# A graph layer on eight cores: LayerNorm by pairs of tiles, the message bias on VectorE, and the first difference ahead of the tap sums

## The chip, the cores and the metric

The kernel runs on the eight NeuronCores of one Trainium2 chip. Each core takes 4 of the 32 graphs and no core talks to another. The metric is the device time of the slowest core in microseconds. A core has five engines with queues of their own: TensorE (PE: matmuls, with its weight loads shown as PEld), VectorE (DVE), ScalarE (ACT), GpSimd (POOL) and SyncE (SP, here only for transfers). Each engine runs its instructions in program order; between engines there are only semaphores, which an instruction counts up when it is done and another engine waits on.

## What is computed

Every graph has 256 nodes of 128 features. The reference, cut to what matters:

```python
h = relu(layernorm(x))                          # per node, over the 128 features
# branch 1: two convolutions along the nodes
c = relu(bn1(conv1(h)))                         # width 1
x_conv = relu(bn2(conv2(c)) + h)                # width 17, padding 8
# branch 2: message passing
s = h @ w_se.T + b_se                           # 3 coordinates
A = exp(-|s_i - s_j|^2) * adj
msg = relu(h @ w_msg.T + b_msg)
x_nmp = A @ msg
# GRU cell on [x_conv, x_nmp] with state h
gi = [x_conv, x_nmp] @ w_ih.T + b_ih ;  gh = h @ w_hh.T + b_hh
r, z = sigmoid(gi_r + gh_r), sigmoid(gi_z + gh_z)
out = x + (1 - z) * tanh(gi_n + r * gh_n) + z * h
```

## The kernel before

A core holds 1024 tokens (4 graphs of 256) in 8 tiles of 128 tokens. The tiles are grouped in two ways: in pairs (`GROUP = 2`, which are the transfers of x), and in halves (`HALF = 512` tokens, 4 tiles, the even and odd nodes of all graphs). Everything is written by hand, with one list of instructions for each engine; the order in the list is the order of the work.

**Front.** x comes in four transfers of two tiles, 0 and 2 from SP's queue, 1 and 3 from ACT's. DVE makes the statistics of all 8 tiles (`norm_stats`, L351, two tiles a call; `norm_moments`, L357, four tiles a call, which gives variance and minus mean). POOL raises the variance to the power -1/2 (L212 to L215, four tiles at once). Normalizing is shared: DVE does tiles 0, 1, 4, 5 and 6 (`norm_apply`, L367, one operation), ACT does tiles 2, 3 and 7 (`centre` and `scaled`, two operations each). PE transposes four tiles into one PSUM bank (`transpose_x`, L603), ACT evacuates the 512 columns with the Relu (`h_evac`, L241). The result is `h`, features on the partitions. PE then runs conv1 by halves, the messages (`messages(q, j)`, L621: lot q of tiles, from half j of `h`) and the space products (`space_points`, L630).

The message bias lies along the free axis there, so PE adds it: `message_bias` (L617) multiplies a matrix of ones with `brow_parts`, in which DVE has put the bias as a high and a low part in two rows (L441 to L446), and the message products add to that in PSUM. ACT then evacuates with a Relu (L258).

**Warm-up.** While PE has nothing to do, it multiplies `ones` with itself (`warm`, L599): 13 times at the start, then 1, 1 and 2 times after the statistics, the variance and the reciprocal deviation.

**Middle.** The convolution of width 17 is done by a fast algorithm: sums of taps (`tap_sum`, L383) times differences of the four phases of `c1` (`dif0` L473, `dif_ab`, `pair_ab`, `dif_cd`, `pair_cd`). The first group of products (`pair_out(0, ...)` and `own_out(0)`, L697 to L704) is in fp32, the others are in parts: every factor is split in a rounded high part (made by ACT) and a low part (made by DVE, `low`, L380), and three products stand for one. So DVE has a long list: from L469 to L515 the tap sums, differences and low parts, from L553 the sums of the results (`p_sum`), `wg_lo`, `base_sum`, four `affinity` products (the exponential of ACT times the mask), and for both halves `own_sum`, `pair_sum`, `content_lo`, `aggregate_lo`.

**End.** PE multiplies the gate weights with the parts of `h`, of the content `xc` and of the aggregate `agg`. The first gate group waits for `xcl_done` 1 (L750), the first product with the aggregate for `agl_done` 2 (L753), which DVE gives with its last `aggregate_lo`. Behind that come the tanh functions, the last DVE operations and three output transfers.

SP's queue issues x (0, 2), `first_sb` (the weights of conv1, of the messages and space products, and the vectors), `w2_raw`, `wg_raw`, then waits for `w2_raw` (L190) and issues `mask` and `res`.

Of the kernel before, what the change touches and what calls it, by code (L numbers as in the profile page):

```python
# [4 lines left out]
P = 128  # L5
# [27 lines left out]
WARM_UP, WARM_STATS, WARM_VAR, WARM_RSTD = 13, 1, 1, 2  # L33
# [14 lines left out]
def gnn_layer(nc, x_tok, x_chan, mask_t, first, bias_rows, w2, wg, out):  # L48
# [3 lines left out]
    with ctx:  # L52
# [3 lines left out]
        def sem(name):  # L56
# [5 lines left out]

        brow, brow_hi, brow_low_row = sb("brow", [P, P]), sb("brow_hi", [P, P], f32r), sb("brow_low_row", [P, P])
        brow_parts, ones_r = sb("brow_parts", [P, P], f32r), sb("ones_r", [P, P], f32r)
# [37 lines left out]
        B_TRANS, B_CONV1, B_MSG, B_SE, B_WARM = (0, 1), (2, 3), (4, 5), 6, 7  # L102
# [9 lines left out]
        pool_chain, ident_set, half_set, ones_set, ones_r_set, pad_set = (  # L112
            sem(n) for n in ("pool_chain", "ident_set", "half_set", "ones_set", "ones_r_set", "pad_set"))
# [26 lines left out]
        rh_done, brow_zero, brow_hi_done, brow_low_done, bias_set, e_done, nk_done, y_done = (  # L140
            sem(n) for n in ("rh_done", "brow_zero", "brow_hi_done", "brow_low_done", "bias_set", "e_done", "nk_done",
                             "y_done"))
# [4 lines left out]
        def half_tiles(k):  # L147
            return slice(k * HALF_TILES, (k + 1) * HALF_TILES)

# [33 lines left out]
        def _(sp):  # L183
            for g in (0, 2):
                at = slice(g * GROUP, (g + 1) * GROUP)
                sp.dma_start(xt[:, at], x_tok[:, at]).then_inc(s_x[g], 16)  # L186
# [4 lines left out]
            sp.dma_start(mask[:], mask_t).then_inc(s_mask, 16)  # L191
            sp.dma_start(res[:], x_chan).then_inc(s_res, 16)
# [7 lines left out]
        def _(pool):  # L200
# [26 lines left out]
        def _(act):  # L227
            for g in (1, 3):
                at = slice(g * GROUP, (g + 1) * GROUP)
                act.dma_start(xt[:, at], x_tok[:, at]).then_inc(s_x[g], 16)  # L230
            act.wait_ge(brow_zero, 1)
            act.dma_start(brow[0:2], bias_rows).then_inc(s_row, 16)
# [25 lines left out]
            def messages_evac(q):  # L258
                act.wait_ge(ms_mm, q + 1)
                act.activation(msg[:, half_tiles(q)], message_lot(q), ACT.Relu).then_inc(ms_act, 1)  # L260

            def space_line(k):
                act.wait_ge(se_mm, 1)
                act.activation(s_lin[:, k], bank[B_SE][:, 0:N_NODE], ACT.Identity, bias=base_f[:, k:k + 1],
                               scale=(rows, twice_rows)[k][:, 0:1]).then_inc(lin_act, 1)
# [32 lines left out]
            act.wait_ge(affine_chain, 6)  # L298
# [4 lines left out]
            act.wait_ge(se_mm, 1)  # L303
# [32 lines left out]
            for b in range(CORE_B):  # L336
                affinity(b)
            content_hi(1)
# [11 lines left out]
        def _(dve):  # L350
# [6 lines left out]
            def norm_moments(k):  # L357
                dve.wait_ge(st_done, 2 * k + 2)
                for t in range(HALF_TILES * k, HALF_TILES * (k + 1)):
                    last = dve.bn_aggr(moments[:, t], stats[:, t])  # L360
                last.then_inc(mom_done, 1)
                dve.wait_ge(mom_done, k + 1)
                at = half_tiles(k)
# [7 lines left out]
            def h_hi_part(k):  # L371
                dve.wait_ge(h_done, k + 1)
# [40 lines left out]
            def update(q):  # L413
# [6 lines left out]
            dve.memset(brow[:], 0.0).then_inc(brow_zero, 1)  # L420
# [7 lines left out]
            dve.wait_ge(ones_set, 1)  # L428
            dve.tensor_copy(ones_r[:], ones[:]).then_inc(ones_r_set, 1)
# [21 lines left out]
            dve.wait_ge(rstd_done, 2)  # L451
            for t in (4, 5, 6):
                norm_apply(t)
# [12 lines left out]
            h_hi_part(1)  # L466
# [4 lines left out]
            dve.wait_ge(pad_set, 1)  # L471
            dve.wait_ge(c1_act, 1)
# [340 lines left out]
```

## Time and profile before

| | |
|---|---|
| time, median of 3 runs | 54.22 us (54.09 to 54.33) |
| the profiled execution | 53.72 us |
| its span on the slowest core (core 0) | 51.7 us |
| spans of the eight cores | 50.6 to 51.7 us |
| PE busy | 45.6 us (88% of the span), 273 matmuls |
| DVE busy | 40.5 us (78%), 98 instructions |
| ACT busy | 25.1 us (49%), 44 instructions |
| POOL busy | 4.7 us (9%), 14 instructions |
| chain that ended last | PE 60%, DMA 20%, DVE 7% |

The profile records one execution: each instruction with its start and duration on its engine. The span goes from the first to the last instruction of a core; the time of an execution is some 2 us longer. "Idle before" is the time that an engine stood still ahead of an instruction, with what ended it. The chain of waits follows the work that ended last back to the start: at each step to what released it, or to the instruction before it on its engine. Durations of neighbouring instructions on one engine overlap a little, so the distance between two starts is often shorter than the duration.

### The profile page before, as it was taken

The numbers are of one execution on the slowest core, as the hardware profiler recorded it, in microseconds if no ns is written. First come the engines' busy times: TensorE is split into PE (matmuls) and PEld (weight loads), VectorE is DVE, ScalarE is ACT, GpSimd is POOL, SyncE is SP. The second block draws the span as 40 slices with busy tenths as digits, with TensorE's granted clock in tenths as the row PEclk, the third lists the DMA queues.
The fourth block names the chain that finished last, engine by engine and source line by source line (L and its number), as shares of the span: only waits on it lengthen the run. The fifth ranks groups of instructions, "written<-read, shape, count | busy, mean of one in ns | idle before, by whom it ended". The sixth has DMA issues, their size and how long they took to land.

```text
span 51.7 us, 777 instructions; the slowest of 8 cores (50.6 to 51.7 us)
## 1 busy us (share of the span) xinstructions
PE 45.6 (88%) x273; PEld 39.1 (76%) x273; DVE 40.5 (78%) x98; ACT 25.1 (49%) x44; POOL 4.7 (9%) x14
## 2 busy tenths in 40 slices
PE   1999997999799999999999999999999999997000
PEld 1999964582588888899987999988878878795000
DVE  3209999885999999999999899999592494859810
ACT  0270576095999990899201940435405505555100
POOL 4300767600000000000000000000000000000000
PEclk9999999999999999999999999999999999999965
DMA  0497889851269930000000000000000000000441
GB/s 0 146 230 133 198 272 307 291 224 43 29 254 412 419 121 6 0 0 0 0 0 0 0 0 0 13 0 0 0 0 0 0 0 0 0 0 0 181 168 57
DMA packets 1735, 4.52 MB, mean 88 GB/s; under 512 B 194, under 2 KB 1092, under 8 KB 1476
## 3 DMA queue, kind: packets, MB, share of 16 engines
q1 hardware_dynamic: 1440, 4.22, 26.2%
q10 hardware_dynamic: 292, 0.26, 1.6%
q8 instruction: 2, 0.03, 0.2%
q14 instruction: 1, 0.01, 0.0%
HBM read 3.96 MB, written 0.52 MB: 87 GB/s over the span
## 4 chain that ended last, share of the span: by engine, by line
PE 60%; DMA 20%; DVE 7%; issue 4%; SPq 2%; ACT 1%; DVEq 0%
PE bank L591 39%; DMA w_raw<-w 20%; PE bank L596 19%; DVE cand L411 3%; PE bank L652 2%; SPq L186 2%; DVE w_sum L384 1%; ACT tz L283 1%; DVE dif L473 1%; DVE final L417 1%; SPq L187 1%; DVEq L416 0%
## 5 line engine op out<-in xcount | busy, mean ns | idle before, releaser
L601 PE MATMUL bank<-ones 128*128 128x128 f32 x34 | 6.2, 362 | 1.0 <-DVE ones L419 1.0
L601 PEld LDWEIGHTS bank<-ones 128*128 128x128 f32 x34 | 5.9, 271 | 1.2 <-DVE ones L419 1.0
L596 PE MATMUL bank<-dif,w_sum 128*128 128x256 f32 x16 | 3.9, 383 | 0.4 <-DVE dif L473 0.4
L591 PE MATMUL bank<-xa_hi,wa_hi 128*128 128x256 f32 x14 | 4.0, 285 | 0.0
L591 PE MATMUL bank<-xa_lo,wa_hi 128*128 128x256 f32 x14 | 4.0, 285 | 0.0
L591 PE MATMUL bank<-xa_hi,wa_lo 128*128 128x256 f32 x14 | 4.0, 284 | 0.0
L252 ACT ACTIVATE bank<-bank 128x512 f32<-128x512 f32 x4 | 2.1, 589 | 3.4 <-PE bank L652 3.4
L596 PEld LDWEIGHTS bank<-dif,w_sum 128*128 128x128 f32 x16 | 2.9, 188 | 1.0 <-issue 0.6
L596 PE MATMUL bank<-mask,msg 128*128 128x256 f32 x16 | 3.6, 379 | 0.0
L591 PE MATMUL bank<-xb_hi,wb_hi 128*128 128x256 f32 x12 | 3.5, 294 | 0.0
L591 PE MATMUL bank<-xb_hi,wb_lo 128*128 128x256 f32 x12 | 3.4, 286 | 0.0
L591 PE MATMUL bank<-xb_lo,wb_hi 128*128 128x256 f32 x12 | 3.4, 285 | 0.0
L354 DVE BATCH_NORM_STATS2 stats<-xt 128x6 f32<-128x128 f32 x8 | 1.7, 280 | 2.0 <-DMA xt<-x_tok 2.0
L596 PEld LDWEIGHTS bank<-mask,msg 128*128 128x128 f32 x16 | 3.0, 190 | 0.4
L384 DVE TENSOR_TENSOR w_sum<-w_raw 128x512 f32<-128x512 f32 x4 | 2.7, 685 | 0.7 <-DMA w_raw<-w 0.7
L256 ACT ACTIVATE xc_hi<-xc 128x512 fp32r<-128x512 f32 x2 | 1.3, 630 | 3.5 <-DVE xc L534 3.5
L591 PE MATMUL bank<-h_hi,wg_hi 128*128 128x512 f32 (+1 forms) x7 | 2.9, 418 | 0.0
L273 ACT ACTIVATE tr<-bank,bias_c 128x512 f32<-128x512 f32 x2 | 1.4, 690 | 2.9 <-PE bank L591 2.9
L394 DVE SCALAR_TENSOR_TENSOR tr<-tr,ghn 128x512 f32<-128x512 f32 x2 | 1.4, 692 | 1.7 <-ACT tr L273 1.7
L591 PEld LDWEIGHTS bank<-xa_lo,wa_hi 128*128 128x128 f32 x14 | 2.6, 189 | 0.0
L591 PEld LDWEIGHTS bank<-xa_hi,wa_hi 128*128 128x128 f32 x14 | 2.6, 188 | 0.0
L591 PEld LDWEIGHTS bank<-xa_hi,wa_lo 128*128 128x128 f32 x14 | 2.6, 188 | 0.0
(127 smaller groups left out, 122.6 us busy)
## 6 DMA issues: line engine op xcount, KB each, us to landing
w_raw<-w SPq DMA_DIRECT2D x1, 1088.0 KB, 10.1
mask<-mask_t SPq DMA_DIRECT2D x1, 1024.0 KB, 5.7
wg_raw<-wg SPq DMA_DIRECT2D x1, 576.0 KB, 11.0
res<-x_chan SPq DMA_DIRECT2D x1, 512.0 KB, 8.0
xt<-x_tok ACTq DMA_DIRECT2D x2, 128.0 KB, 3.8
xt<-x_tok SPq DMA_DIRECT2D x2, 128.0 KB, 3.7
out<-final SPq DMA_DIRECT2D x1, 256.0 KB, 2.2
out<-final SPq DMA_DIRECT2D x2, 128.0 KB, 1.9
```

Of the source, the lines that this page charges most:

```text
L186: sp.dma_start(xt[:, at], x_tok[:, at]).then_inc(s_x[g], 16)
L252: act.activation(bank[B_DIST[b]][:], bank[B_DIST[b]][:], ACT.Exp).then_inc(exp_done, 1)
L256: act.activation(xc_hi[:, halves(2 - c)], xc[:, halves(2 - c)], ACT.Relu).then_inc(xch_done, 1)
L273: act.activation(tr[:, halves(1 - c)], bank[B_R[c]][:], ACT.Tanh, bias=bias_c[:, 2:3], scale=0.5)\
L354: last = dve.bn_stats(stats[:, t], xt[:, t])
L384: dve.tensor_tensor(w2_sum[:, k], w2_raw[:, a:a + 13:4], w2_raw[:, b:b + 13:4], ALU.add).then_inc(done, 1)
L394: dve.scalar_tensor_tensor(tr[:, at], tr[:, at], 1.0, ghn[:, at], ALU.add, ALU.mult).then_inc(rg_done, 1)
L411: dve.scalar_tensor_tensor(cand[:, at], tz[:, at], 1.0, cand[:, at], ALU.subtract, ALU.mult).then_inc(nk_done, 1)
L591: last = pe.matmul(out_, w, x, start=first and q == 0, stop=last_ and q == len(pairs) - 1)
L596: last = pe.matmul(out_, w, x, start=q == 0, stop=q == len(terms) - 1)
L601: pe.matmul(bank[B_WARM][:, 0:P], ones[:], ones[:], start=True, stop=True)
L652: last = pe.matmul(bank[B_DIST[b]][:, m * N_NODE:(m + 1) * N_NODE], factor[at, 0, m * P:(m + 1) * P], factor[at, 1], start=True, stop=True)
```

## The change

- LayerNorm runs by pairs of tiles: after the statistics of a pair come its moments, its power on POOL (four calls for two tiles each, in the place of two for four), and its normalizing, the even tile on DVE, the odd one on ACT. Transposes and their evacuation go by pairs too: four banks' halves, `B_TRANS = (0, 1, 0, 1)`, 256 columns each.
- conv1 waits for both pairs of its half. PE's order is: transposes 0 and 1, conv1(0), messages(0, 0), transposes 2, messages(1, 0), transposes 3, the space products of half 0, conv1(1), the space products of half 1, messages of half 1.
- The message bias no longer goes through PE. Its rows arrive as a full 128x128 tile `bias_m`, by a transfer on SP's queue between `mask` and `res` (64 KB, before 1 KB on ACT's queue). ACT evacuates the messages with Copy, DVE adds the bias behind `p_sum` (two operations on 128x512), and ACT applies the Relu behind the exponentials (two operations); PE's `aggregate` waits for it. The three DVE operations and one copy that prepared the bias on PE, and a memset, are gone.
- DVE makes `dif0` ahead of the tap sums, `h_hi_part(1)` moves from ahead of them to behind `pair_ab`, and `base_sum(2)` from ahead of `affinity` to behind it.
- Warm-up: 10, 1, 1, 1, and 1 after each of the first two pairs of transposes (`WARM_H`).

```diff
-WARM_UP, WARM_STATS, WARM_VAR, WARM_RSTD = 13, 1, 1, 2
+WARM_UP, WARM_STATS, WARM_VAR, WARM_RSTD, WARM_H = 10, 1, 1, 1, 1
...
-        B_TRANS, B_CONV1, B_MSG, B_SE, B_WARM = (0, 1), (2, 3), (4, 5), 6, 7
+        B_TRANS, B_CONV1, B_MSG, B_SE, B_WARM = (0, 1, 0, 1), (2, 3), (4, 5), 6, 7
...
             sp.dma_start(mask[:], mask_t).then_inc(s_mask, 16)
+            sp.dma_start(bias_m[:], bias_rows).then_inc(s_row, 16)
             sp.dma_start(res[:], x_chan).then_inc(s_res, 16)
...
-            for k in range(2):
-                at = half_tiles(k)
-                pool.wait_ge(var_done, k + 1)
+            def norm_power(p):
+                at = pair_tiles(p)
+                pool.wait_ge(var_done, p + 1)
                 pool.tensor_tensor(rstd[:, at], var_eps[:, at], minus_half1[:, at], ALU.pow).then_inc(rstd_done, 1)
+            for p in range(GROUPS):
+                norm_power(p)
             pool.wait_ge(affine_chain, 1)
...
-            def h_evac(k):
-                act.wait_ge(tr_done, k + 1)
-                act.activation(h[:, halves(k)], bank[B_TRANS[k]][:], ACT.Relu).then_inc(h_done, 1)
+            def h_evac(p):
+                act.wait_ge(tr_done, p + 1)
+                act.activation(h[:, pair_tokens(p)], bank[B_TRANS[p]][:, 0:GROUP * P], ACT.Relu).then_inc(h_done, 1)
...
-                act.activation(msg[:, half_tiles(q)], message_lot(q), ACT.Relu).then_inc(ms_act, 1)
+                act.activation(msg[:, half_tiles(q)], message_lot(q), ACT.Copy).then_inc(ms_act, 1)
...
-            act.wait_ge(mean_done, 1)
-            centre(2)
-            centre(3)
-            act.wait_ge(rstd_done, 1)
-            scaled(2, 1)
-            scaled(3, 2)
-            act.wait_ge(mean_done, 2)
-            centre(7)
+            for p in range(2):
+                act.wait_ge(mean_done, p + 1)
+                centre(GROUP * p + 1)
+                act.wait_ge(rstd_done, p + 1)
+                scaled(GROUP * p + 1, p + 1)
             h_evac(0)
-            act.wait_ge(rstd_done, 2)
-            scaled(7, 3)
             h_evac(1)
+            for p in (2, 3):
+                act.wait_ge(mean_done, p + 1)
+                centre(GROUP * p + 1)
+                act.wait_ge(rstd_done, p + 1)
+                scaled(GROUP * p + 1, p + 1)
+            h_evac(2)
+            h_evac(3)
...
             for b in range(CORE_B):
                 affinity(b)
+            for q in range(2):
+                act.wait_ge(mb_done, q + 1)
+                act.activation(msg[:, half_tiles(q)], msg[:, half_tiles(q)], ACT.Relu).then_inc(relu_done, 1)
             content_hi(1)
...
             norm_stats(0)
+            norm_moments(0)
             norm_stats(1)
-            norm_moments(0)
-            norm_stats(2)
-            norm_stats(3)
             norm_moments(1)
             dve.wait_ge(rstd_done, 1)
             norm_apply(0)
-            norm_apply(1)
-            dve.wait_ge(s_row, 16)
-            dve.tensor_copy(brow_hi[:], brow[:]).then_inc(brow_hi_done, 1)
-            dve.wait_ge(brow_hi_done, 1)
-            dve.tensor_scalar(brow_low_row[:], brow_hi[:].bitcast(f32), ident[:, 1:2], None, ALU.mult)\
-                .then_inc(brow_low_done, 1)
-            dve.wait_ge(brow_low_done, 1)
-            dve.tensor_tensor(brow_parts[:], brow[:], brow_low_row[:], ALU.subtract).then_inc(bias_set, 1)
+            norm_stats(2)
+            dve.wait_ge(rstd_done, 2)
+            norm_apply(2)
+            norm_moments(2)
+            norm_stats(3)
+            norm_moments(3)
+            dve.wait_ge(rstd_done, 3)
+            norm_apply(4)
             dve.wait_ge(s_first, 16)
...
-            dve.wait_ge(rstd_done, 2)
-            for t in (4, 5, 6):
-                norm_apply(t)
+            dve.wait_ge(rstd_done, 4)
+            norm_apply(6)
             dve.wait_ge(scale_pow, 1)
...
             h_hi_part(0)
             h_lo_part(0)
-            h_hi_part(1)
+            dve.wait_ge(pad_set, 1)
+            dve.wait_ge(c1_act, 1)
+            dve.tensor_tensor(dif0[:], shifted(c1[:, 0], UC), twice(c1[:, 1, :, 0:UC]), ALU.subtract).then_inc(d0_done, 1)
 
             dve.wait_ge(s_w2, 16)
             tap_sum(S01, 0, 1, s01_done)
             tap_sum(S23, 2, 3, s23_done)
-            dve.wait_ge(pad_set, 1)
-            dve.wait_ge(c1_act, 1)
-            dve.tensor_tensor(dif0[:], shifted(c1[:, 0], UC), twice(c1[:, 1, :, 0:UC]), ALU.subtract).then_inc(d0_done, 1)
...
+            h_hi_part(1)
             h_lo_part(1)
...
+            dve.wait_ge(s_row, 16)
+            for q in range(2):
+                dve.wait_ge(ms_act, q + 1)
+                dve.tensor_tensor(msg[:, half_tiles(q)], msg[:, half_tiles(q)],
+                                  bias_m[:].unsqueeze(1).to_broadcast([P, HALF_TILES, P]), ALU.add).then_inc(mb_done, 1)
             dve.wait_ge(wg_hi_done, 2)
             low(wg_lo[:, CON:AGG + 1], wg_raw[:, CON:AGG + 1], wg_hi[:, CON:AGG + 1]).then_inc(wg_lo_done, 1)
             base_sum(1)
-            base_sum(2)
             dve.wait_ge(s_mask, 16)
             for b in range(CORE_B):
                 affinity(b)
+            base_sum(2)
...
-            transpose_x(0, 2)
-            pe.wait_ge(ones_r_set, 1)
-            pe.wait_ge(bias_set, 1)
-            for q in range(2):
-                message_bias(q)
+            transpose_x(0)
+            warm(WARM_H)
+            transpose_x(1)
+            warm(WARM_H)
             pe.wait_ge(s_first, 16)
             conv1(0)
-            transpose_x(1, 1)
-            for q in range(2):
-                messages(q, 0)
+            messages(0, 0)
+            transpose_x(2)
+            messages(1, 0)
+            transpose_x(3)
+            space_points(0)
             conv1(1)
-            space_points()
+            space_points(1)
             for q in range(2):
                 messages(q, 1)
```

## Rows read from the trace of the kernel before

**Rows 1.** Chain of waits, core 0: start us, us, what

```profile
13.49 0.64 DVE dif L473
...
14.28 6.32 PE bank L596 x28
```

**Rows 2.** Spans of the cores: us, mean granted TensorE clock

```profile
core 0: 51.7 us, clock 0.979
...
core 4: 51.5 us, clock 0.979
...
core 7: 51.1 us, clock 0.975
```

**Rows 3.** Chain of waits, core 4, front: start us, us, what

```profile
1.16 4.66 DMA xt<-x_tok
...
8.83 0.70 PE bank L618 x2
9.53 0.86 PE bank L615 x2
...
10.83 0.89 PE bank L625 x8
11.72 0.92 PE bank L615 x2
```

**Rows 4.** DVE timeline (start, us busy, idle before), core 0, then window PE, PEld, DVE

```profile
12.20 1.29 DVE L384 TENSOR_TENSOR w_sum<-w_raw 128x512 f32<-128x512 f32 x2 [0.70 <-DMA w_raw<-w]
...
27.46 1.28 DVE L520 TENSOR_TENSOR base<-p_sum,h 128x512 f32<-128x512 f32 x2
28.89 2.48 DVE L388 TENSOR_TENSOR mask<-bank,mask 128x512 f32<-128x512 f32 x4
...
36.92 0.69 DVE L545 TENSOR_TENSOR agg_lo<-bank,agg_hi 128x512 fp32r<-128x512 f32 x1 [0.54 <-ACT agg_hi L269]
...
12.20:36.39 24.19, 23.80 (x163) 21.17 (x163) 23.74 (x38) 15.00 (x27) 0.00 (x0) 1.00 0.18 68
```

**Rows 5.** PE timeline, core 0, first product that reads `agg`

```profile
38.19 0.40 PE L591 MATMUL bank<-agg_hi,wg_hi 128*128 128x512 f32 x1
```

**Rows 6.** Timelines of DVE, POOL and ACT, core 4, front

```profile
3.58 0.87 DVE L354 BATCH_NORM_STATS2 stats<-xt 128x6 f32<-128x128 f32 x4 [1.76 <-DMA xt<-x_tok]
...
9.67 0.16 DVE L455 TENSOR_TENSOR scale_c<-scale_c,first_sb 128x2 f32<-128x2 f32 x1
...
10.25 0.41 DVE L373 CAST h_hi<-h 128x512 fp32r<-128x512 f32 x1
10.70 0.69 DVE L377 TENSOR_TENSOR h_lo<-h,h_hi 128x512 fp32r<-128x512 f32 x1
11.49 0.43 DVE L373 CAST h_hi<-h 128x512 fp32r<-128x512 f32 x1
11.84 1.28 DVE L384 TENSOR_TENSOR w_sum<-w_raw 128x512 f32<-128x512 f32 x2
...
5.22 1.03 POOL L215 TENSOR_TENSOR rstd<-var_eps,minus_half 128x4 f32<-128x4 f32 x1 [3.08 <-DVE var_eps L364]
...
8.84 0.80 POOL L217 TENSOR_TENSOR scale_c<-tmp_c,minus_half 128x2 f32<-128x2 f32 x1 [0.33 <-DVE bias_c L449]
...
11.36 0.77 ACT L247 ACTIVATE c<-bank,bias_c,scale_c 128x512 f32<-128x512 f32 x1
```

**Rows 7.** DVE timelines, core 7 (three rows), then core 3

```profile
3.53 0.87 DVE L354 BATCH_NORM_STATS2 stats<-xt 128x6 f32<-128x128 f32 x4 [1.72 <-DMA xt<-x_tok]
...
10.99 1.29 DVE L384 TENSOR_TENSOR w_sum<-w_raw 128x512 f32<-128x512 f32 x2
...
27.84 2.48 DVE L388 TENSOR_TENSOR mask<-bank,mask 128x512 f32<-128x512 f32 x4 [0.30 <-ACT bank L252]
...
8.32 0.17 DVE L448 TENSOR_SCALAR tmp_c<-first_sb 128x2 f32<-128x2 f32 x1 [0.26 <-DMA first_sb<-first]
```

**Rows 8.** Window, core 0: busy PE, PEld, DVE, ACT, POOL; PE clock, DMA

```profile
7.34:8.95 1.61, 1.25 (x6) 0.86 (x7) 1.54 (x9) 0.99 (x3) 1.28 (x2) 1.00 1.04 317
```

More of the change, by code:

```diff
@@ L61, in gnn_layer @@
         wse_sb, vcol = first_sb[:, 2 * P:2 * P + FEAT], first_sb[:, 2 * P + FEAT:FIRST]
-        brow, brow_hi, brow_low_row = sb("brow", [P, P]), sb("brow_hi", [P, P], f32r), sb("brow_low_row", [P, P])
-        brow_parts, ones_r = sb("brow_parts", [P, P], f32r), sb("ones_r", [P, P], f32r)
+        bias_m = sb("bias_m", [P, P])
         p_own, p_sum = sb("p_own", [P, QB]), sb("p_sum", [P, 2 * QB])
@@ L139, in gnn_layer @@
                              "cand_done"))
-        rh_done, brow_zero, brow_hi_done, brow_low_done, bias_set, e_done, nk_done, y_done = (
-            sem(n) for n in ("rh_done", "brow_zero", "brow_hi_done", "brow_low_done", "bias_set", "e_done", "nk_done",
-                             "y_done"))
+        rh_done, mb_done, relu_done, e_done, nk_done, y_done = (
+            sem(n) for n in ("rh_done", "mb_done", "relu_done", "e_done", "nk_done", "y_done"))
         def halves(k):
@@ L148, in half_tiles, with pair_tiles, pair_tokens @@
             return slice(k * HALF_TILES, (k + 1) * HALF_TILES)
+        def pair_tiles(p):
+            return slice(GROUP * p, GROUP * (p + 1))
+        def pair_tokens(p):
+            return slice(GROUP * P * p, GROUP * P * (p + 1))
         def shifted(x, n):
@@ L355, in norm_stats, with norm_moments @@
                 last.then_inc(st_done, 1)
-            def norm_moments(k):
-                dve.wait_ge(st_done, 2 * k + 2)
-                for t in range(HALF_TILES * k, HALF_TILES * (k + 1)):
+            def norm_moments(p):
+                dve.wait_ge(st_done, p + 1)
+                at = pair_tiles(p)
+                for t in range(GROUP * p, GROUP * (p + 1)):
                     last = dve.bn_aggr(moments[:, t], stats[:, t])
                 last.then_inc(mom_done, 1)
-                dve.wait_ge(mom_done, k + 1)
-                at = half_tiles(k)
+                dve.wait_ge(mom_done, p + 1)
                 dve.tensor_scalar(var_eps[:, at], moments[:, at, 1:2], EPS, None, ALU.add).then_inc(var_done, 1)
@@ L601, in warm, with transpose_x @@
                     pe.matmul(bank[B_WARM][:, 0:P], ones[:], ones[:], start=True, stop=True)
-            def transpose_x(k, by_act):
-                for q in range(HALF_TILES):
-                    t = HALF_TILES * k + q
-                    if q < HALF_TILES - by_act:
-                        pe.wait_ge(xn_done, (0, 2)[k] + q + 1)
-                    else:
-                        pe.wait_ge(xa_done, (0, 2)[k] + q - (HALF_TILES - by_act) + 1)
-                    last = pe.transpose(bank[B_TRANS[k]][:, q * P:(q + 1) * P], xt[:, t], ident[:])
+            def transpose_x(p):
+                pe.wait_ge(xn_done, p + 1)
+                pe.wait_ge(xa_done, p + 1)
+                for i, t in enumerate(range(GROUP * p, GROUP * (p + 1))):
+                    last = pe.transpose(bank[B_TRANS[p]][:, i * P:(i + 1) * P], xt[:, t], ident[:])
                 last.then_inc(tr_done, 1)
             def conv1(k):
-                pe.wait_ge(h_done, k + 1)
+                pe.wait_ge(h_done, 2 * k + 2)
                 pe.matmul(bank[B_CONV1[k]][:], w1_sb, h[:, halves(k)], start=True, stop=True).then_inc(c1_mm, 1)
-            def message_bias(q):
-                pe.matmul(message_lot(q), ones_r[:], brow_parts[:].unsqueeze(1).to_broadcast([P, HALF_TILES, P]),
-                          start=True, stop=False)
             def messages(q, j):
@@ L624, in messages, with space_points @@
                     b = (HALF_TILES * q + i) // MT
-                    last = pe.matmul(o[:, i], h[:, j * HALF + b * P:j * HALF + (b + 1) * P], wm_sb, start=False,
-                                     stop=i == HALF_TILES - 1)
+                    last = pe.matmul(o[:, i], h[:, j * HALF + b * P:j * HALF + (b + 1) * P], wm_sb, start=True,
+                                     stop=True)
                 if j == MT - 1:
                     last.then_inc(ms_mm, 1)
-            def space_points():
-                h_batch = h[:].rearrange("p (m b n) -> p b m n", m=MT, b=CORE_B)
+            def space_points(m):
                 for b in range(CORE_B):
-                    o = bank[B_SE][FEAT * b:FEAT * (b + 1), 0:N_NODE]
-                    last = pe.matmul(o.rearrange("p (m n) -> p m n", m=MT), wse_sb, h_batch[:, b], start=True, stop=True)
+                    o = bank[B_SE][FEAT * b:FEAT * (b + 1), m * P:(m + 1) * P]
+                    last = pe.matmul(o, wse_sb, h[:, m * HALF + b * P:m * HALF + (b + 1) * P], start=True, stop=True)
                 last.then_inc(se_mm, 1)
@@ L672, in _ @@
             warm(WARM_UP)
-            pe.wait_ge(st_done, 2)
+            pe.wait_ge(st_done, 1)
             warm(WARM_STATS)
```

24 lines of the change are left out of this document (9 added, 15 removed).

## Prediction

> **What bounds the kernel now.** I read the chain of waits of the slowest core first, then the spans of the cores, then the chain and the front instructions of other cores, and last the instructions of DVE (VectorE), where this change is paid for. On core 0, TensorE (PE) is on the chain without a gap from 14.28 us until its last gate products; [rows 1] shows the first of its groups. Ahead of that stand the arrival of `w2_raw` at 12.2, two tap sums, and the first difference (0.64 us). So core 0 waits for DVE, which waits for a transfer. The cores are close: 51.7, 51.5 and 51.1 us for cores 0, 4 and 7, and no core is over 51.7 [rows 2]. On core 4 the chain is another: the third pair of x tiles lands 4.66 us after its issue, and then PE works from the message bias (0.70 us) to the second conv1 (11.72) and beyond it without a rest [rows 3]. A change has to shorten both kinds.
>
> The second resource is DVE. From the first tap sum at 12.20 it is busy 23.74 of the 24.19 us up to 36.39. Its idle time before the last `agg_lo` is 0.54 us (waiting for ScalarE's copy), and before `affinity` 0.15 us (27.46 + 1.28 = 28.74 against 28.89) [rows 4]. That `agg_lo` ends at 36.92 + 0.69 = 37.61, and PE begins the product that waits for it at 38.19 [rows 5]. The handover from DVE to PE takes 0.15 us (14.13 to 14.28 [rows 1]), so 0.43 us of slack is left there. DVE's slack over the whole middle is 0.15 + 0.54 + 0.43 = 1.12 us on core 0. On core 7 the idle time before `affinity` is 0.30 [rows 7], which makes 1.27 us; core 4, whose PE is also ahead of DVE there, has as much.
>
> **The change, part by part.** First PE's front. Taken out are the two `message_bias` matmuls (0.70 us on core 4's chain [rows 3]) and DVE's three instructions that prepare them. Four conv1 and message groups, the transposes and the space products keep their count; space products go in 16 entries of 128 columns for 8 of 256, 0.3 us of them ahead of the second conv1. I count in offsets from a core's first `bn_stats` (3.58 on core 4 [rows 6]). Four stats take 0.87 and the first power starts at 1.64. With two tiles the statistics are 0.53 shorter, so it starts at 1.11. A power of two tiles takes 0.80 against 1.03 for four [rows 6]; rstd of pair 0 is there at 1.9, of pair 1 at 2.8 (its power starts 0.92 later, at 2.0). Then ScalarE scales tile 3 (to 3.2), PE transposes, ScalarE evacuates 256 columns (0.42, my estimate between the 0.77 of 512 columns with scale and bias [rows 6] and half of that), and conv1(0) starts at 4.2. Behind it come messages, transposes of pair 2, messages and transposes of pair 3 (0.86 [rows 3], half of 0.89 for each lot of messages [rows 3], and 0.22 for each pair of transposes, which are as many array passes of 128 columns as half a lot), so the last evacuation starts at 6.6 and ends at 7.0, and conv1(1) starts at 7.1. On core 4 that is 10.7, where it started at 11.72 [rows 3]. Less 0.15 us for the longer space products behind it, PE could start the filter products 0.85 us earlier, at 13.4 instead of 14.3. Core 0 comes to the same 13.4, from 14.28. If nothing else bound, this 0.85 us would be the gain.
>
> Now DVE's front, by the same offsets. DVE waits for rstd of pair 1 (2.8), applies, makes the moments of pair 2 (power at 3.7 to 4.5), the statistics of pair 3 (power at 4.6 to 5.4), and then POOL takes its power for the batch-norm scales (5.4 to 6.2), behind four powers instead of two. From the row after that power to `h_hi_part(0)` pass 0.58 us (9.67 to 10.25), from there to `h_lo_part(0)` 0.45, and from there 0.60 until DVE is free [rows 6]: 7.9. The first difference follows, 0.64 us [rows 1], and the first tap sum starts at 8.5. The evacuation of conv1 that the difference waits for starts at 7.0 and takes 0.77 [rows 6], so it is 0.1 us ahead; every DVE instruction of the middle is queued behind that wait, so this margin matters. On core 4 the tap sum starts at 12.1 (11.84 before), on core 0, whose first stats come 0.2 us later, at 12.3 (12.20 before [rows 4]), on core 7 at 12.05 (10.99 before [rows 7]).
>
> DVE's middle: out goes the difference, which now lies ahead (-0.64). In comes `h_hi_part(1)`, which lay ahead (+0.35, from 11.49 to 11.84 [rows 6]), and the two bias adds on 128x512. No row shows such an add with a broadcast operand; the nearest are the two `base` sums, 1.28 us for both, the first 0.60 to the start of the next [rows 4]. I take 1.20 for the pair, the floor being 0.8 (two casts of 0.41 [rows 6]) and the ceiling 1.4 (two full durations of 0.69). Moving `base_sum(2)` behind `affinity` adds nothing before the last `agg_lo`. The Trainium skill's "VectorE: DVE Perf Modes", section "The DRAIN you can't avoid", says that the next operation starts when the pipe is empty; the tap sums, 0.68 us each, start 0.61 us apart here [rows 4]. By that sentence the adds would cost 1.36 and the result would be 0.16 us later than below.
>
> The sum for DVE against its slack, per core: core 0: +0.13 (later start) - 0.64 + 0.35 + 1.20 = 1.04, slack 1.12, result -0.1. Core 4: +0.26 + 0.91 = 1.17, slack 1.27, result -0.1. Core 7: +1.06 + 0.91 = 1.97, slack 1.27, result +0.7, and its span goes from 51.1 to 51.8. Core 3 is served late by `first_sb` (8.32 [rows 7]), 0.3 to 0.4 us after conv1(0) could start by the offsets; most of that reaches the difference, and its span stays under core 7's. So the cores move together: the late ones gain a tenth, the early ones lose half a microsecond, and the slowest comes to 51.6 to 51.8. PE arrives early and then stands for about 0.6 us ahead of the `agg` products. That is the forecast: the 0.85 us of PE's front is given back there.
>
> ScalarE's two extra Relus (at most the 0.77 of its 128x512 row [rows 6] each) lie after `affinity`, where it idles until `xc`: `affinity`'s four DVE products (28.89 to 31.4 [rows 4]) and two sums lie between, so they cost nothing; without that cover they would delay `content_hi(1)` by up to 1.5. The `bias_m` transfer goes on SP's queue between `mask` and `res`: one issue more on a queue that then waits for the output; `res` is first used behind the last `agg_lo`, `bias_m` shortly before the `base` sums, 14 us after `mask` is issued. It is 64 KB, behind `mask`, so it can delay neither `mask` nor `w2_raw`. Taking ScalarE's bias DMA away frees its queue ahead of its table load, where it waits for x anyway.
>
> Fewer warm-up matmuls: 13 to 10 at first. The granted clock is 1.00 (the 2.4 GHz level) in the stretch of transposes and bias, in which PE is busy 1.25 of 1.61 us [rows 8]. The gaps between transposes and conv1 get longer (about 1.1 us of work in 2.6). The Trainium skill, "TensorE: Matmul & The Clock Gate", section "Part 4: PE-mode transpose", says that transposes don't count as busy in the way that matmuls do, which speaks against this change. Here the clock stayed at 1.00 across transposes and a gap. By that sentence it would fall, and the rival below would hold.
>
> **The sum.** The profiled execution took 53.72 us with a span of 51.7; some 2.0 lie around it. The median is 54.22, 0.5 above. On core 0 and 4, -0.1; with core 7 at about the old maximum, 0. I take -0.1: 53.6 for an execution like the profiled one, 54.1 for the median.
>
> **The rivals.** (1) DVE has room after all: POOL's powers or the adds are cheaper, or the middle can be compressed; then PE's 0.85 us counts in full or in most part. Price: -0.6 to -0.85, so 53.5. For it: POOL's durations are rough. Against it: DVE has under 0.5 us of idle time in 24. Chance 0.22. (2) The first difference's wait stops DVE: on a core where `first_sb` or a late x pair delays conv1(0) or the fourth evacuation by more than the 0.1 us margin, all tap sums stand behind that wait, and the delay goes one for one into `agg_lo` and the end. Core 3's 0.4 us late `first_sb` shows the size; on the slowest core it gives +0.4 to +0.5, 54.6. It decides from a delay of 0.1 us. Chance 0.23. (3) The clock falls to 1.2 GHz between transposes: conv1(0), messages and conv1(1), some 2.5 us of work, double in part; +1.5, 55.7. Chance 0.07. (4) The change doesn't do what it says, because the slowest core is set by a late `w2_raw`: then the difference is out of the chain but the adds are in it, +0.9 against 1.12 of slack; gain 0.2, 54.0, inside the forecast.
>
> **How the numbers follow.** Forecast 0.48: 54.1, own range 53.8 to 54.4. Rival 1: 0.22, rival 2: 0.23, rival 3: 0.07. The range, 53.5 to 54.7, takes in rivals 1 and 2, and the bounds of the adds (-0.4 to +0.2). A measurement here can tell about 0.5%, 0.27 us. Faster by more: rival 1 and a fifth of the forecast, 0.32. Slower by more: rivals 2 and 3, less a tail, 0.27. Same: 0.41.
>
> **What would show it.** In the changed kernel: no `message_bias`; the filter products start near 13.4 on core 0; the first tap sum near 12.1 to 12.3 on every core; DVE without idle time from there to `agg_lo`; a PE stall of about 0.6 us ahead of the reset gate's `agg` products. If that stall is missing and the end is 0.8 us earlier, rival 1 holds. If DVE idles ahead of the first difference, rival 2. If the message matmuls of the front lie twice as far apart as before (0.89 for eight [rows 3]), rival 3. A power of two tiles that isn't 0.8, or adds far from 0.6, would make the sum wrong.

## The result: 0.9% slower, and the profile after

The changed kernel takes 54.41 us in the median of 20 runs, the kernel before 54.01 in 20 runs. The ratio is 1.0088 (95% interval 1.0067 to 1.0110), about 0.48 us. The profiled execution took 54.56 us with a span of 52.8. By the 0.5% of the prediction that is slower. Forecast were 54.1 us and a gain of 0.1.

The page of the changed kernel, core 7 (the slowest), parts 1 and 4, then the spans of the cores:

```profile
PE 45.9 (87%) x275; PEld 38.6 (73%) x275; DVE 41.1 (78%) x98; ACT 27.2 (51%) x50; POOL 5.4 (10%) x16
...
DVE 51%; PE 19%; issue 9%; DMA 8%; ACT 6%; POOL 2%; DVEq 0%
```

```profile
core 0: 51.9 us, clock 0.993
...
core 3: 51.5 us, clock 1.000
core 4: 51.8 us, clock 0.980
...
core 6: 52.7 us, clock 0.999
core 7: 52.8 us, clock 1.000
```

Before, PE carried 60% of the chain and DVE 7%. Now DVE carries 51% and PE 19%. The work is nearly the same; another engine sets the end. The DVE timeline of core 7 shows how (start, us, idle before):

```profile
4.79 0.49 DVE L363 BATCH_NORM_STATS2 stats<-xt 128x6 f32<-128x128 f32 x2 [3.11 <-DMA xt<-x_tok]
...
11.39 0.41 DVE L382 CAST h_hi<-h 128x512 fp32r<-128x512 f32 x1
11.84 0.69 DVE L386 TENSOR_TENSOR h_lo<-h,h_hi 128x512 fp32r<-128x512 f32 x1
12.76 0.73 DVE L471 TENSOR_TENSOR dif<-c 128x544 f32<-128x544 f32 x1 [0.22 <-ACT c L251]
13.40 1.29 DVE L393 TENSOR_TENSOR w_sum<-w_raw 128x512 f32<-128x512 f32 x2
14.79 0.69 DVE L478 TENSOR_TENSOR w_sum<-w_sum 128x512 f32<-128x512 f32 x1
...
17.29 0.42 DVE L382 CAST h_hi<-h 128x512 fp32r<-128x512 f32 x1
17.74 0.69 DVE L386 TENSOR_TENSOR h_lo<-h,h_hi 128x512 fp32r<-128x512 f32 x1
...
27.81 1.28 DVE L563 TENSOR_TENSOR msg<-msg,bias_m 128x512 f32<-128x512 f32 x2
...
37.89 1.28 DVE L548 TENSOR_TENSOR agg_lo<-bank,agg_hi 128x512 fp32r<-128x512 f32 x2
```

The two `agg_lo` now follow each other; the 0.54 us ahead of the last one [rows 4] are gone. `affinity` has no idle time ahead of it either. On PE the same core shows two stops that the kernel before did not have (PE timeline):

```profile
36.66 0.39 PE L599 MATMUL bank<-h_hi,wg_lo 128*128 128x512 f32 x1
37.33 0.48 PE L599 MATMUL bank<-xc_hi,wg_hi 128*128 128x512 f32 x1 [0.28 <-DVE xc_lo L543]
...
38.58 0.40 PE L599 MATMUL bank<-h_hi,wg_lo 128*128 128x512 f32 x1
39.23 0.50 PE L599 MATMUL bank<-agg_hi,wg_hi 128*128 128x512 f32 x1 [0.26 <-DVE agg_lo L548]
```

The second answers to [rows 5]. From the first filter product to this one, core 7 took 39.23 - 14.43 = 24.80 us, and core 0 before 38.19 - 14.28 = 23.91. Nearly all of this difference of 0.89 lies in the two places shown: the product behind each wait starts 0.67 and 0.65 us after the one before it, where such products follow each other by 0.24 us without a wait, so the two stops cost 0.43 and 0.42 us. (The idle times in the rows are smaller, since a product's modelled end lies behind the point at which the next could have started.) So PE lost 0.9 us to waits for DVE, and its earlier start is spent.

**The offset from the first x pair.** I took each core's first `bn_stats` (S) and the start of the first product with `agg` (G); what follows G takes 13.4 to 14.0 us on every core of both traces. Below, "taps" is the start of the first tap sum.

| core | before: S, taps, G | G - S | after: S, taps, G | taps - S | G - S |
|---|---|---|---|---|---|
| 0 | 3.81, 12.20, 38.19 | 34.38 | 3.85, 12.45, 38.27 | 8.60 | 34.42 |
| 4 | 3.58, 11.84, 37.98 | 34.40 | 3.81, 12.41, 38.24 | 8.60 | 34.43 |
| 6 | 3.82, 11.70, 37.85 | 34.03 | 4.45, 13.05, 38.88 | 8.60 | 34.43 |
| 7 | 3.53, 10.99, 37.14 | 33.61 | 4.79, 13.40, 39.23 | 8.61 | 34.44 |

After the change every core but core 3 (8.84, late `first_sb`) lies at taps - S = 8.60 to 8.61. Before, the offset G - S was 33.6 and 33.7 on the two cores that waited for no transfer behind the first x pair (7 and 1), 33.8 to 34.0 on three that lost a little (3, 5 and 6), and 34.4 where `w2_raw` (core 0) or the third x pair (cores 2 and 4) came 0.7 us late. Against the first two kinds the changed kernel is 0.4 to 0.8 us longer, against the last it is level. No core of the changed kernel's trace waited for `w2_raw` or the third x pair, so the last comparison sets a late core beside one in time.

### The profile page after: what moved, and what is told of

Same layout as the page of the kernel before. It is cut to its first block, busy times and chain, and to the rows that moved or that the text cites. A ratio compares the mean times of both kernels' runs of the same rounds, so it can differ in the third digit from the quotient of the medians.

```text
span 52.8 us, 798 instructions; the slowest of 8 cores (51.5 to 52.8 us)
## 1 busy us (share of the span) xinstructions
PE 45.9 (87%) x275; PEld 38.6 (73%) x275; DVE 41.1 (78%) x98; ACT 27.2 (51%) x50; POOL 5.4 (10%) x16
## 4 chain that ended last, share of the span: by engine, by line
DVE 51%; PE 19%; issue 9%; DMA 8%; ACT 6%; POOL 2%; DVEq 0%
PE bank L599 14%; DMA xt<-x_tok 8%; DVE mask L397 4%; DVE w_sum L393 4%; DVE wa_lo L390 4%; DVE cand L420 3%; DVE base L530 3%; DVE wg_lo L390 3%; DVE base L523 2%; PE bank L620 2%; DVE wb_lo L390 2%; DVE xb_lo L390 2%; DVE msg L563 2%; DVE agg_lo L548 2%; DVE xa_lo L390 2%
## 5 line engine op out<-in xcount | busy, mean ns | idle before, releaser
L219 POOL TENSOR_TENSOR rstd<-var_eps,minus_half 128x2 f32<-128x2 f32 x4 | 3.0, 745 | 5.0 <-DVE var_eps L373 5.0
L239 ACT ACTIVATE xt<-xt,minus_mean 128x128 f32<-128x128 f32 x4 | 1.6, 391 | 2.9 <-DVE minus_mean L374 2.9
L599 PE MATMUL bank<-xc_hi,wg_hi 128*128 128x512 f32 (+1 forms) x7 | 2.6, 374 | 0.3 <-DVE xc_lo L543 0.3
L599 PE MATMUL bank<-agg_hi,wg_hi 128*128 128x512 f32 (+1 forms) x7 | 2.6, 377 | 0.3 <-DVE agg_lo L548 0.3
```

The source lines that it names most:

```text
L239: act.activation(xt[:, t], xt[:, t], ACT.Identity, bias=minus_mean[:, t]).then_inc(ctr_done, 1)
L599: last = pe.matmul(out_, w, x, start=first and q == 0, stop=last_ and q == len(pairs) - 1)
```

## The experiments

Each was timed in five rounds beside the kernel before. Ratios are to that kernel, with the 95% interval.

**1. The adds on POOL.**

```diff
-                dve.tensor_tensor(msg[:, half_tiles(q)], msg[:, half_tiles(q)], ..., ALU.add)
...
+                pool.tensor_tensor(msg[:, half_tiles(q)], msg[:, half_tiles(q)], ..., ALU.add)
```

> The changed kernel with its two bias adds moved from DVE to POOL, which has nothing to do after 11.5 us. Theory A (DVE's list sets the end: the tap sums start at first stats + 8.6, and the stalls of PE, 0.2 + 0.3 + 0.27 us on core 0, are DVE's lateness): the list is 1.1 us shorter, the stalls go, 0.7 to 0.8 us off, about 53.7 us, ratio to the kernel before 0.993. Rival B (PE's front or the transfers set the end): no change, 54.4. Rival C (POOL's adds take DVE's access to SBUF): DVE's operations beside them get longer and part of the gain is lost.

Measured: 56.85 us, ratio 1.049 (1.042 to 1.057): much slower, which no theory had in this size. The POOL timeline of its core 5, then DVE's:

```profile
19.08 3.47 POOL L235 TENSOR_TENSOR msg<-msg,bias_m 128x512 f32<-128x512 f32 x2 [7.78 <-DMA bias_m<-bias_rows]
```

```profile
19.02 0.68 DVE L395 TENSOR_TENSOR wa_lo<-w_sum,wa_hi 128x512 fp32r<-128x512 f32 x1
19.62 1.79 DVE L395 TENSOR_TENSOR xa_lo<-pair_ab,xa_hi 128x544 fp32r<-128x544 f32 x1
21.34 2.42 DVE L395 TENSOR_TENSOR wa_lo<-w_raw,wa_hi 128x1152 fp32r<-128x1152 f32 x1
```

The low part of 128x544, a subtraction on DVE that takes 0.71 elsewhere, took 1.79, and the next, of 128x1152, 2.42 for 1.35. From tap sum to `p_sum` passed 15.9 us for 13.75. So POOL's 3.47 us took over 2 us from DVE. On this core PE then stood still for 1.88 us, and the granted clock fell (windows of core 5; columns as in [rows 8]):

```profile
19.10:22.60 3.50, 2.84 (x13) 2.03 (x11) 3.50 (x3) 2.74 (x4) 3.44 (x2) 1.00 0.05 18
22.60:27.00 4.40, 3.18 (x18) 3.19 (x19) 4.40 (x8) 1.75 (x5) 0.00 (x0) 0.74 0.01 2
```

A mean of 0.74 means that part of that stretch ran at the 1.2 GHz level and part at 2.4. Cores 0, 5 and 7 lost clock behind such a stop and had G - S = 37.1. Core 6 had the same stop of 1.88 us and kept 1.00; it and the other four had 35.5 to 35.7. Set beside core 6, some 1.2 of the 2.7 us over the changed kernel's 34.43 is DVE's lateness and 1.5 the clock. Rival C of the expectation holds, several times larger than it was put.

**2. No adds.** The message bias is left out.

```diff
-                dve.tensor_tensor(msg[:, half_tiles(q)], ..., ALU.add).then_inc(mb_done, 1)
...
-                act.wait_ge(mb_done, q + 1)
+                act.wait_ge(ms_act, q + 1)
```

> The changed kernel without the two bias adds: the message bias is left out. Theory A: as with the adds on POOL, 53.7 us, and the difference between the two is what POOL's access costs DVE, none by A, some tenths by C. Rival B: 54.4 us.

Measured: 53.28 us, ratio 0.987 (0.982 to 0.992). Core 0, with S at 4.55, has its PE row without a wait:

```profile
38.04 0.40 PE L594 MATMUL bank<-agg_hi,wg_hi 128*128 128x512 f32 x1
```

G - S is 33.49, 0.94 less than with the adds, and no core lies above 33.52. The expectation was 53.7 us; the ratio is 2.2% (1.2 us) below the changed kernel's, so 0.2 to 0.3 us more than the offsets explain. With the adds away, PE's earlier start counts: DVE's two adds hide it. Rival B falls.

**3. The bias part alone** on the kernel before.

```diff
-            for q in range(2):
-                message_bias(q)
...
+            for q in range(2):
+                dve.wait_ge(ms_act, q + 1)
+                dve.tensor_tensor(msg[:, half_tiles(q)], ..., ALU.add).then_inc(mb_done, 1)
...
+            for q in range(2):
+                act.wait_ge(mb_done, q + 1)
+                act.activation(msg[:, half_tiles(q)], msg[:, half_tiles(q)], ACT.Relu).then_inc(relu_done, 1)
```

> The kernel before with the bias part of the change alone (no bias matmuls, no preparation on DVE, two adds and two Relus in the middle, base_sum(2) behind affinity); LayerNorm, transposes and the first difference stay. Theory A: both fronts are 0.7 us earlier where w2_raw is there in time, and the adds (1.1) go into DVE's slack of 1.1 to 1.3 us: 53.4 to 53.7 us, ratio 0.990 to 0.995. Rival D (the adds are what makes the change slow): over 54.0 us, ratio over 1.

Measured: 53.83 us, ratio 0.997 (0.9935 to 1.0004), just above the 53.4 to 53.7 expected and not distinct from the kernel before. The adds are taken in by the slack: no stop on PE, 37.91 - 14.06 = 23.85 us from the first filter product to `agg` on core 0. A part of the missing gain is that conv1 also waits for the evacuation of `h`: on core 4 before, that evacuation ended at 9.1 while the bias matmuls ended at 9.5, so only 0.4 us of their 0.70 [rows 3] stood alone on the chain. Rival D (the adds by themselves) falls.

**4. Bias part and first difference** on the kernel before.

```diff
             h_lo_part(0)
-            h_hi_part(1)
+            dve.wait_ge(c1_act, 1)
+            dve.tensor_tensor(dif0[:], ...)
             tap_sum(S01, ...); tap_sum(S23, ...)
...
+            h_hi_part(1)
             h_lo_part(1)
```

> The same with the first difference ahead of the tap sums and h_hi_part(1) behind pair_ab, so all but the pairs of LayerNorm, PE's new order and the warm-ups. Theory A: DVE's list after w2_raw is 0.3 us shorter on cores where w2_raw is late, else equal: 53.3 to 53.6 us, and the pairs cost 0.8 to 1.0 us on top of it in the changed kernel. Rival D: 54.3, and the pairs cost nothing.

Measured: 54.73 us, ratio 1.011 (1.006 to 1.017). My expectation of 53.3 to 53.6 was wrong by more than a microsecond. DVE on core 0:

```profile
10.61 0.69 DVE L377 TENSOR_TENSOR h_lo<-h,h_hi 128x512 fp32r<-128x512 f32 x1
12.49 0.72 DVE L458 TENSOR_TENSOR dif<-c 128x544 f32<-128x544 f32 x1 [1.19 <-ACT c L244]
13.13 1.28 DVE L384 TENSOR_TENSOR w_sum<-w_raw 128x512 f32<-128x512 f32 x2
14.52 0.69 DVE L465 TENSOR_TENSOR w_sum<-w_sum 128x512 f32<-128x512 f32 x1
```

DVE stood still for 1.19 us with all tap sums behind it, though `w2_raw` had been there since 11.6. This is the wait of rival 2 in the prediction, in the old front, where the evacuation of conv1 comes later.

**5. The bias on PE again**, in the changed kernel: bias matmuls for the warm-ups between the transposes, two of the three preparing operations on ScalarE ahead of x.

```diff
             transpose_x(0)
-            warm(WARM_H)
+            message_bias(0)
             transpose_x(1)
-            warm(WARM_H)
+            message_bias(1)
...
+            act.wait_ge(s_row, 16)
+            act.activation(brow_hi[:], brow[:], ACT.Copy).then_inc(brow_hi_done, 1)
+            act.activation(brow_low_row[:], brow_hi[:].bitcast(f32), ACT.Copy, scale=ident[:, 1:2])
             for p in range(2):
                 act.wait_ge(mean_done, p + 1)
```

> The changed kernel with the bias part undone: two bias matmuls stand where the two warm-ups between the transposes stood, two of the three preparing operations run on ScalarE ahead of x, one on DVE while it waits for rstd; no adds, no extra Relus. Theory A: DVE's list is 1.1 us shorter and PE's stalls (0.9 us) go: as the run without adds, 53.2 to 53.5 us, ratio to the kernel before 0.985 to 0.992. Rival F (the front pays 0.4 to 0.7 for the bias): 53.7 to 54.0.

Measured: 53.75 us, ratio 0.9956 (0.9925 to 0.9987). It is the only complete version whose interval lies below 1, and it beats the changed kernel by some 1.3%. Core 0 had G - S = 38.06 - 4.58 = 33.48, the same as without adds. The gain fell short of the expectation and lies in rival F's range. On the cores that got x early, the bias row came well behind x and held ScalarE (its timeline, core 3, S at 3.34):

```profile
4.75 0.31 ACT L294 ACTIVATE brow_hi<-brow 128x128 fp32r<-128x128 f32 x1 [1.22 <-DMA brow<-bias_rows]
5.16 0.40 ACT L297 ACTIVATE brow_low_row<-brow_hi,ident 128x128 f32<-128x128 f32 x1
5.47 0.39 ACT L242 ACTIVATE xt<-xt,minus_mean 128x128 f32<-128x128 f32 x1
```

There G - S was 34.06. How much of the shortfall that explains is not settled, since the slowest core of that execution (core 7) had 33.54.

**6. The difference back behind the tap sums**, in the changed kernel; the reverse of the diff of experiment 4.

> The changed kernel with the first difference behind the tap sums again and h_hi_part(1) ahead of them. Theory A (only the wait of DVE for the first c1 evacuation, 0.22 us, is paid for the new place): 0.2 us less than the changed kernel, 54.2, ratio 1.003 to 1.007. Rival G (the new place is what makes it slow, as the step of 0.9 us in the last runs suggests): 53.7 or less.

Measured: 53.86 us, ratio 1.0006 (0.998 to 1.004). It gave back 0.8%, 0.44 us, against an expected 0.2. On core 7 the tap sums started at 12.49, S at 4.49:

```profile
11.55 0.69 DVE L386 TENSOR_TENSOR h_lo<-h,h_hi 128x512 fp32r<-128x512 f32 x1
12.16 0.42 DVE L382 CAST h_hi<-h 128x512 fp32r<-128x512 f32 x1
12.49 1.29 DVE L393 TENSOR_TENSOR w_sum<-w_raw 128x512 f32<-128x512 f32 x2
13.70 0.72 DVE L476 TENSOR_TENSOR dif<-c 128x544 f32<-128x544 f32 x1
```

G - S is 34.00, 0.44 less, and it nearly adds up. `h_hi_part(1)` follows 0.61 after the start of `h_lo`, where the difference in the changed kernel followed 0.92 after (12.76 - 11.84): 0.31 us. And the sum of the two tap sums starts 1.39 after the first of them in the changed kernel (13.40 to 14.79), where two tap sums take 1.21; it has to wait for the second, and before, the difference stood between them: 0.18 us. Together DVE's list is 0.49 shorter. That it comes to 0.44 fits PE: it now starts its filter products at 14.56, S + 10.07 (S + 9.64 in the changed kernel), and needs 23.93 us to G without a stop, so here PE and DVE bind at nearly the same moment.

**7. The difference alone** on the kernel before, the diff of experiment 4 alone.

> The kernel before with the first difference ahead of the tap sums alone. Theory A: DVE waits about 1.2 us for the first c1 evacuation with all tap sums queued behind, but its slack of 1.1 to 1.3 us takes that in, and cores with a late w2_raw gain: 53.8 to 54.1 us, ratio 0.995 to 1.002; the two parts are harmless alone and too much together. Rival G: 54.5 or more.

Measured: 53.84 us, ratio 1.0014 (0.998 to 1.005). DVE waited 0.85 to 1.8 us for conv1's evacuation. On the four cores with 0.85 or 0.86, whose first x pair came late (S from 4.44 to 4.80), G - S is 33.61 or 33.62, as on core 7 before: the slack took the wait in, as expected.

**8. The pairs alone**: the edits of experiments 5 and 6 together.

> Both undone: the pairs of LayerNorm, the new order on PE and the space products by halves alone, with the bias on PE and the first difference in its old place. Theory A: PE's front gain of some 0.5 to 0.8 us counts: 53.2 to 53.5 us, ratio 0.985 to 0.992. Rival H (the pairs gain nothing over the kernel before, POOL's four powers take it back): 54.0.

Measured: ratio 1.005 (1.0007 to 1.0094), not the expected 0.985 to 0.992. Rival H, that the pairs gain nothing, holds. Without the adds PE is the bound again, and what counts is its start. The first filter product needs the difference, which again comes behind two tap sums (core 0, S at 3.82; DVE, then PE):

```profile
13.01 0.72 DVE L487 TENSOR_TENSOR dif<-c 128x544 f32<-128x544 f32 x1
```

```profile
13.88 1.98 PE L610 MATMUL bank<-dif,w_sum 128*128 128x256 f32 x8
```

PE starts 10.06 after S, where it was 9.64 in the changed kernel and in experiment 5, and 9.76 on core 7 before: the tap sums start at S + 7.99 here, at S + 7.46 there. DVE stood 0.44 and 0.30 us in this front for two of POOL's powers. So the same move of the difference to the front gains without the adds (G - S from 33.98 to 33.48) and loses with them (from 34.00 to 34.44).

**9. The adds twice.**

```diff
+                dve.tensor_tensor(spare[:, half_tiles(q)], msg[:, half_tiles(q)], ..., ALU.add)
                 dve.tensor_tensor(msg[:, half_tiles(q)], msg[:, half_tiles(q)], ..., ALU.add).then_inc(mb_done, 1)
```

> The changed kernel with two more adds of 128x512 on DVE beside the bias adds, their results unused. Theory A (DVE has no slack left, each us on its list is a us at the end): 1.1 to 1.2 us more, 55.5 us, ratio to the kernel before about 1.03. Rival B (PE's front or the transfers set the end): at most 0.5 more.

Measured: 55.65 us, ratio 1.034 (1.029 to 1.039), 1.2 to 1.4 us over the changed kernel by the medians and by the ratios. The slowest core: S 5.24, and (PE timeline)

```profile
40.88 0.50 PE L601 MATMUL bank<-agg_hi,wg_hi 128*128 128x512 f32 x1 [0.26 <-DVE agg_lo L548]
```

G - S = 35.64, 1.20 more for two more adds; the four start 0.60 apart. Every microsecond on DVE's list is one at the end.

**10. The warm-ups of before** in the changed kernel.

```diff
-WARM_UP, WARM_STATS, WARM_VAR, WARM_RSTD, WARM_H = 10, 1, 1, 1, 1
+WARM_UP, WARM_STATS, WARM_VAR, WARM_RSTD, WARM_H = 13, 1, 1, 2, 1
```

> The changed kernel with the warm-ups of the kernel before (13, 1, 1, 2) and one between the transposes. Theory A: the clock was not the matter, 54.3 to 54.5 us, or 0.1 more by the longer queue ahead of the first transposes. Rival 3 (the fewer warm-ups cost clock): 0.3 us or more off.

Measured: ratio 1.0154 (1.011 to 1.020), some 0.3 us slower than the changed kernel, and above the 54.3 to 54.5 expected. Rival 3 is wrong in sign here: more warm-ups don't help, they stand in the way. On its core 3, S at 3.76, PE was in the warm-up without a rest from 1.04 until the transposes (PE timeline from 2.69 on):

```profile
2.69 5.15 PE L609 MATMUL bank<-ones 128*128 128x128 f32 x27
7.68 0.38 PE L615 MATMUL bank<-ident,xt 128*128 128x128 f32 x2
```

In the changed kernel core 3 began its transposes at 5.80 with S at 3.32, so 2.48 after S and not 3.92. With conv1 later by that, DVE waited 1.19 us for the evacuation ahead of the first difference, and G - S is 35.40, 0.97 more than 34.43: beyond the usual 0.22 the wait went one for one to the end. The cores with S at 4.36 and later kept 34.43.

**11. Three adds on the kernel before**, 1.8 us of DVE behind `p_sum`.

```diff
+            for k in range(3):
+                dve.tensor_tensor(spare[:, k], w2_raw[:, 0:4], w2_raw[:, 4:8], ALU.add)
             dve.wait_ge(wg_hi_done, 2)
```

> The kernel before with three adds of 128x512 on DVE behind p_sum, 1.8 us in all, results unused. The slack read from the trace was 1.1 to 1.3 us, so by theory A 0.5 to 0.7 us are left over: 54.4 to 54.7, ratio 1.009 to 1.013. If the slack was misread and is zero: 1.8 us more, ratio 1.033.

Measured: 54.39 us, ratio 1.008 (1.0045 to 1.012). By the ratio some 0.4 of 1.8 us arrives at the end (0.2 to 0.65 by its interval). On the cores where PE stops for `agg_lo` (2, 4 and 6) it takes 24.34 us from the first filter product to G, 0.43 more than the 23.91 of core 0 before. So the slack was 1.3 to 1.4 us, a little over what the idle times and the handover had given (1.12 to 1.27). DVE, core 6:

```profile
26.20 1.88 DVE L558 TENSOR_TENSOR spare<-w_raw 128x512 f32<-128x512 f32 x3
...
36.88 1.28 DVE L545 TENSOR_TENSOR agg_lo<-bank,agg_hi 128x512 fp32r<-128x512 f32 x2
```

**The parts side by side**, ratios to the kernel before:

| | neither | adds on DVE | difference first | both |
|---|---|---|---|---|
| old front (halves) | 1 | 0.997 | 1.001 | 1.011 |
| new front (pairs) | 1.005 | 1.001 | 0.996 | 1.009 |

The same by offsets, each on a core that waited for no late transfer: start of the first filter product less S, then G - S:

| | neither | adds on DVE | difference first | both |
|---|---|---|---|---|
| old front (halves) | 9.76, 33.61 | 9.80, 33.65 | 9.77, 33.62 | 9.74, 34.32 |
| new front (pairs) | 10.06, 33.98 | 10.07, 34.00 | 9.64, 33.48 | 9.64, 34.44 |

PE needs 23.84 to 23.93 us between the two, and in six of the eight cells that is all there is: PE binds. Only where adds and difference come together does DVE bind. In the old front each of them alone is taken in by one slack of some 1.3 us, and together they are over it and cost 1.1%. In the new front the parts interact in another way. With the difference behind the tap sums PE starts 0.43 later, so the adds just fit; with it ahead of them PE starts earlier, and the adds then cost 1.3%. Against its own empty cell the pair of parts costs only 0.4% there.

## Why the prediction was wrong

**What bounds the kernel** was read rightly: PE on the chain, DVE close behind it, with a slack of 1.1 to 1.3 us. Experiment 11 found 1.3 to 1.4.

**PE's front.** Said was a start at 13.4 on core 0; it was 13.49, which is S + 9.64. The second conv1 was put at S + 7.1 and came at 7.24 on core 7. (The terms listed for the evacuation ahead of it add up to S + 6.4, not to the 6.6 written; it started at 6.8.) But the gain of 0.85 us was reckoned on cores 0 and 4, which were late. On core 7 before, the first filter product stood at 13.29, S + 9.76, so on a core in time PE gained 0.12. Of the gain the prediction said that DVE would give it back. It did: 0.9 us more from there to the first product with `agg`, where a stall of about 0.6 ahead of that product was expected; two stops came, 0.43 ahead of the `xc` product and 0.42 ahead of the `agg` product.

**DVE's front.** The tap sums were put at S + 8.5 and came at S + 8.60. DVE had its last low part behind it earlier than said (S + 7.65 for 7.9), but the evacuation ended at S + 7.85 (said 7.77), and DVE started another 0.12 us behind it, a step put at nothing. So the margin of 0.1 us at the difference did not exist; DVE waited 0.22 us there on core 7 and, with `first_sb` late, 0.45 on core 3.

**DVE's middle.** The adds cost 1.20 for the pair, as taken. The sentence of the Trainium skill's "VectorE: DVE Perf Modes", section "The DRAIN you can't avoid", would have made it 1.36; the same section adds that a next operation that isn't held starts earlier, and with that the trace agrees: experiment 9 measured 1.20 for two. Two terms were short. The sum of the two tap sums starts 0.18 us later than by DVE's pace, a wait for the second tap sum that the difference had covered: an edit costed at nothing whose cover went. And `h_hi_part(1)` took 0.45 where 0.35 was taken (17.29 to 17.74), since the low part behind it now waits for it. So the list grew by 1.19 and not 0.91. The slack was under-read by nearly as much. The handover from DVE to PE was put at 0.15 us, and the stalled PE began 0.06 after the last `agg_lo` (37.89 + 1.28 = 39.17 to 39.23). And each of the two idle times hides 0.08 more, because an operation that waits for nothing starts that much before the end of the one ahead of it (0.60 apart at 0.68 each). That makes 1.37 on core 0 and 1.52 on cores 4 and 7 for 1.12 and 1.27, and fits experiment 11. With the measured starts of the tap sums (0.21, 0.34 and 1.15 later after S) the sum gives +0.03, +0.01 and +0.82 for cores 0, 4 and 7, and G - S moved by +0.04, +0.03 and +0.83.

**The step that failed** is the one from the cores to the kernel: "the late ones gain a tenth, the early ones lose half a microsecond, and the slowest comes to 51.6 to 51.8", and "I take -0.1". Two terms were wrong in it. The per-core results were each some 0.13 us too low (core 0: -0.1 said, +0.04 in G - S; core 4: -0.1 and +0.03; core 7: +0.7 and +0.83), 0.1 from DVE's front and the rest from its middle, where the errors nearly cancelled; that they did was luck. And the weights were wrong: the sum was made for the two cores that were slowest in one execution, through a late `w2_raw` and a late third x pair. In that execution the first x pair came early on every core, 3.4 to 3.8. In the profiled executions behind it, of the changed kernel and its variants, the slowest core was in eight of twelve the one whose first pair came latest, up to 5.24. Such a core has the offset of a core in time (experiment 7, in the old front: 33.61 with S at 4.80, the slowest core), and in the changed kernel it pays the 0.4 to 0.8 us that separate 34.43 from 33.6 to 34.0. The measured 0.48 us lies in that range and not near core 0's 0.04. That the kernel before, too, mostly ends on such a core is inferred: its one trace has no S above 3.82. The price was in the text as a term, nearly of its right size, and was then dropped as harmless because core 7 was early in that execution.

**The rivals.** Rival 1 (DVE has room) fell with the PE stops. Rival 2 had the right kind of wait. It is 1.19 us in the old front (experiment 4), and in experiment 10, where the warm-ups made conv1 late, it went to the end one for one, as rival 2 says. In the changed kernel itself it is 0.22 to 0.23 us on seven cores without any lateness, which rival 2 did not have, and a part of the 0.44 that the new place costs (experiment 6). Rival 3 (the clock) fell: the granted clock was 1.00 on every core from 1 to 38 us, also across the gaps of about 0.3 us around the transposes. What "TensorE: Matmul & The Clock Gate" of the Trainium skill says of transposes in its "Part 4: PE-mode transpose", that they don't count as PE-busy in the same way, is not seen in this granted clock of 1.00. Rival 4 stays open: no core of the changed kernel's trace waited for `w2_raw`.

## What to carry to other kernels

Where two engines are both nearly full, write down the slack of the second one and charge every part of a change to it, one after the other: parts that are each free can be over the slack together. Make the sum for each core's own kind of delay and then ask which kind sets the time in most executions; one profile shows one draw of transfer times. A gain reckoned on a core that was late (0.85 us here) can be the lateness and not the work: on a core in time it was 0.12. Before an operation is moved ahead of a list, ask what it waits for and what it had covered where it stood.

## What the runs showed of the hardware

A POOL `tensor_tensor` on 128x512 with both inputs in SBUF took 1.42 to 2.07 us in experiment 1 (the pair 2.83 to 4.14 over the cores) against 0.68 on DVE, and it isn't free for DVE: operations of DVE beside it took 1.79 us for 0.71 and 2.42 for 1.35, and DVE lost more than 2 us over the 3.47 of the two adds on core 5. A PE that then stood for 1.88 us had a mean granted clock of 0.74 in the next 4.4 us, but core 6 with the same stop kept 1.00. The 1 KB row of the bias, issued at 1.65 behind two x transfers of its queue, released ScalarE between 4.0 and 5.9 in experiments 5 and 8, after the first statistics of the same core on all sixteen. And the warm-up can last longer than it is meant to: 17 warm-up products took PE until 7.7 on one core, with x there since 3.76.
